# A fused scan and mixture-of-experts kernel: the order of the gate and up products, and the last down product in two row tiles

**Profiler page.** How to read it: one execution, slowest core, us unless ns; L and a number is a source line. 1 busy time by engine, 2 the same in 40 slices (tenths; PEclk the granted TensorE clock), 3 DMA queues, 4 the chain that set the end, 5 groups by cost and what they waited for, 6 DMA issues and landing times. The chain is left out here.

```text
span 191.8 us, 2730 instructions
## 1 busy us (share of the span) xinstructions
PE 180.1 (94%) x807; PEld 139.8 (73%) x807; DVE 177.0 (92%) x270; ACT 95.1 (50%) x156; POOL 159.2 (83%) x124
## 2 busy tenths in 40 slices
PE   7799896999999999999899899999999999989992
PEld 2347584886868888887778688878786778768781
DVE  1889999979699989899999999899999999999982
ACT  2499995463466695252444633434443443342310
POOL 1045899999689999899999999979999999997500
PEclk9999999999999999999999999999999999999997
DMA  6925943899958999997989997969999999992006
GB/s 188 354 79 126 385 160 105 192 224 203 229 125 200 205 227 223 341 292 241 246 186 286 227 278 182 286 154 259 269 271 280 267 240 214 225 219 53 0 9 211
DMA packets 18905, 40.58 MB, mean 212 GB/s; under 512 B 2249, under 2 KB 4618, under 8 KB 18890
## 3 DMA queue, kind: packets, MB, share of 16 engines
q1 hardware_dynamic: 14202, 25.73, 41.3%
q0 software_dynamic: 4144, 14.16, 38.9%
q10 hardware_dynamic: 544, 0.52, 0.8%
HBM read 24.80 MB, written 1.18 MB: 135 GB/s over the span
## 5 line engine op out<-in xcount | busy, mean ns | idle before, releaser
L381 POOL TENSOR_TENSOR bx<-u,bb 128x1024 f32<-128x1024 f32 x31 | 84.3, 2721 | 0.9 <-issue 0.9
L729 DVE TENSOR_TENSOR_SCAN ps<-ps,bx 128x512 f32<-128x512 f32 x64 | 74.8, 1214 | 0.3 <-POOL bx L381 0.3
L946 PE MATMUL ps<-w_r,hid 128*128 128x256 f32 (+1 forms) x272 | 64.8, 381 | 0.8 <-POOL hid L395 0.8
L884 PE MATMUL ps<-xh,wg_h 128*128 128x512 f32 x130 | 55.7, 428 | 4.6 <-DVE qs L756 4.1
L946 PEld LDWEIGHTS ps<-w_r,hid 128*128 128x128 f32 (+1 forms) x272 | 50.8, 189 | 10.8 <-issue 3.3
L572 ACT ACTIVATE th<-ps 128x512 f32<-128x512 f32 (+1 forms) x34 | 20.3, 596 | 74.7 <-PE ps L884 74.7
L884 PE MATMUL ps<-xl,wg_h 128*128 128x512 f32 x130 | 51.3, 395 | 0.0
L884 PE MATMUL ps<-xh,wg_l 128*128 128x512 f32 x130 | 51.3, 395 | 0.0
L562 ACT ACTIVATE ps<-delta,A 128x512 f32<-128x512 f32 x64 | 41.7, 684 | 4.8 <-DVE hc L740 4.8
L395 POOL TENSOR_TENSOR hid<-ag,qs 128x512 f32<-128x512 f32 (+1 forms) x26 | 39.4, 1516 | 4.1 <-DVE ag L767 3.7
L740 DVE TENSOR_TENSOR hc<-ps,cc 128x512 f32<-128x512 f32 x64 | 40.5, 676 | 0.0
(11 more groups left out here) (86 smaller groups left out, 105.5 us busy)
## 6 DMA issues: line engine op xcount, KB each, us to landing
hc<-hc POOLq DMA_DIRECT2D x23, 512.0 KB, 7.6
bb<-rows SPq DMA_DIRECT2D x32, 256.0 KB, 4.8
cc<-rows SPq DMA_DIRECT2D x32, 256.0 KB, 4.4
w_r<-w SPq DMA_DIRECT2D x17, 384.0 KB, 6.5
hc<-soft POOLq DMA_DIRECT2D x2, 512.0 KB, 6.6
out<-xt SPq DMA_DIRECT2D x3, 256.0 KB, 2.2
xt<-x SPq DMA_DIRECT2D x1, 512.0 KB, 5.3
xl<-xnT POOLq DMA_DIRECT2D x1, 512.0 KB, 7.0
```

What stands on the lines that cost most here:

```text
L381: pool.tensor_tensor(bx[:, s % 2, :, :], u[:, :, tokens(b)], bs[:, None, :].to_broadcast([P, KC, L]), ALU.mult).then_inc(bx_ready, KC)
L729: dve.tensor_tensor_scan(ps[:, DA + kc, :], ps[:, DA + kc, :], bx[:, s % 2, kc, :], 0.0, ALU.mult, ALU.add).then_inc(scanned, 1)
L884: last = pe.matmul(ps[:, bank, :], gate_up(wt, m, part * KC + kc), xs[:, kc, tokens(b)], start=kc == 0 and k == 0, stop=kc == KC - 1 and k ...
L946: last = pe.matmul(acc(b)[:, j, :], units(hid, k)[:, j * P:(j + 1) * P], w_r[0:rows_used, m % WS, 2 * KC * P:], start=first and j % 2 == 0 ...
```

**Timings so far.**

| what | before |
|---|---|
| median of 3 runs | 194.29 us |
| the profiled execution's own time | 193.64 us |
| its span | 191.8 us |
| granted TensorE clock, mean | 0.994 |
| PE busy | 180.1 us (94%) |
| DVE busy | 177.0 us (92%) |
| POOL busy | 159.2 us (83%) |
| ACT busy | 95.1 us (50%) |
| DMA, mean | 212 GB/s |

**Computes.**

```python
xn = layernorm(x)
# scan: 256 channels, 16 states
delta, B, C = split(xn @ W_xproj.T)           # 64, 16, 16
delta = softplus(delta @ W_dt.T + b_dt)
h = exp(delta * A) * h + delta * B * xn       # for each state, along the tokens
y = sum_over_states(h * C) + D * xn
# experts: 8 of width 176, top 2 by softmax, and a shared one of width 704
expert(x) = (silu(x @ Wg) * (x @ Wu)) @ Wd
out = x + y + sum(route_e * expert_e(xn)) + sigmoid(xn @ Wsg) * shared(xn)
```

**Change tried.** For 18 of the pairs (k from 8 to 32 that are whole chunks and don't follow a k in HERE) PE takes the gate product ahead of the up product, and DVE forms ag between the scans and the products with C instead of after qs. The product of DVE for the k in HERE stays after qs. For the last pair, DVE writes the two halves of the tokens to partitions 0 to 63 and 64 to 127, the 64 rows of the down weights are stored twice, and the four down products take the two row halves in turn; the two final additions both wait for all four.

```diff
+def gate_first(k):
+    return 8 <= k < NF - 1 and whole(k) and k - 1 not in HERE
...
                 if k in HERE:
                     dve.scalar_tensor_tensor(gate_rows(k), units(th, k), 1.0, gate_rows(k), ALU.add, ALU.mult)\
                        .then_inc(ag_here, 1)
-                    hidden_here(k)
                     return
...
-                dve.tensor_tensor(units(hid, k), units(ag, k), units(qs, k), ALU.mult).then_inc(hid_last, 1)
+                for i in range(2):
+                    t = slice(i * L // 2, (i + 1) * L // 2)
+                    dve.tensor_tensor(hid[i * HALF:(i + 1) * HALF, k % 2, t], ag[0:HALF, k % 2, t], qs[0:HALF, k % 2, t],
+                                      ALU.mult).then_inc(hid_last, 1)
...
-                    if last == NF - 1 and k == 0:
-                        dve.wait_ge(down_half, 1)
-                    else:
-                        dve.wait_ge(down_done, last + 1)
+                    dve.wait_ge(down_done, last + 1)
...
                     for kc in range(KC):
                         scan(k - LEAD, kc)
+                    if gate_first(k):
+                        silu(k)
                     for kc in range(KC):
                         weigh_h(k - LEAD, kc)
                 weigh_up(k)
-                silu(k)
+                if not gate_first(k):
+                    silu(k)
+                if k in HERE:
+                    hidden_here(k)
...
-                    pe.wait_ge(hid_last, 1)
+                    return down_last(k, m, b)
...
-                    if k == NF - 1 and j == 2:
-                        last.then_inc(down_half, 1)
...
+            def down_last(k, m, b):
+                pe.wait_ge(hid_last, 2)
+                for j in range(TB // 2):
+                    for i in range(2):
+                        t = TB // 2 * i + j
+                        r = slice(HALF * i, HALF * i + HALF)
+                        last = pe.matmul(acc(b)[:, t, :], hid[r, k % 2, t * P:(t + 1) * P],
+                                         w_r[r, m % WS, 2 * KC * P:], start=False, stop=True, skip_group_check=True)
                 last.then_inc(down_done, 1)
...
             for k in range(5, NF):
+                if gate_first(k):
+                    gated(k)
                 up(k)
-                if whole(k):
+                if whole(k) and not gate_first(k):
                     gated(k)
...
+    down_order = order.copy()
+    down_order[FULL, HALF:] = order[FULL, :HALF]
...
-        "w": np.concatenate([gu, down[order]], axis=2),
+        "w": np.concatenate([gu, down[down_order]], axis=2),
```

More of the change, by code:

```diff
@@ L211, in build @@
         down_done = sem("down_done")
-        down_half = sem("down_half")
         bx_ready = sem("bx_ready")
@@ L948, in down @@
                                      start=first and j % 2 == 0, stop=True, skip_group_check=True)
+                last.then_inc(down_done, 1)
+            def down_last(k, m, b):
[6 more added lines that the diff above has]
+                                         w_r[r, m % WS, 2 * KC * P:], start=False, stop=True, skip_group_check=True)
                 last.then_inc(down_done, 1)
```

**Estimate beforehand.** From the eighth unit on, three engines were taken to share the limit, with DVE at 4.62 us and PE at 4.63 us. 194.29 - 0.8 + 0.8 - 0.15 gave about 194.1 us, range 193.1 to 195.4 us.

**After the run.** Slower: a run takes 2.4% more time than it did.

The change makes the kernel slower: 198.77 us in the median of 4 runs (198.04 to 199.81) against 194.24 us, a ratio of 1.0235 with a 95% interval of 1.0199 to 1.0272. That is 4.5 us more, and outside the range of the prediction. The profiled execution took 198.24 us, its span is 196.3 us.

What follows compares the result with a forecast made beforehand.

Steps and rivals of the forecast that it cites:

- the danger: Changed units: tanh comes some 1.4 us earlier, but DVE wants it about 1.9 us earlier; PE delays reach DVE sooner.
- 0.8 us won from waits: Over the 100 us touched, some 2 us of waiting is there to win; 0.8 us of it booked as won.
- 0.8 us lost: Changed units: 0.8 us booked as lost, with tanh wanted earlier, PE delays reaching DVE sooner and products with C ending later.
- 0.15 us won at the end: Last down product: two row tiles take about 1.0 us instead of 1.99 us; additions end at 188.9 instead of 189.05.
- strongest way to slower: Thirteen changed units: late exponentials cost 1.3 us; POOL's late link pushes last gated products 0.6 us; 196.0 us without waits won.
- the two shifts: Changed units: gate product and tanh some 1.4 us earlier; DVE's wish for tanh about 1.9 us earlier (1.27 plus 0.68).
- a delay of PE would reach DVE sooner: Changed units: PE no longer stands still for qs (0.25 us), yet its delays reach DVE sooner; no size of its own.
- The exponentials arrive about 0.1 us late: Thirteen changed units without an extra DVE product: exponentials reach the next scans about 0.1 us late, +1.3 us.

**Why the prediction was wrong.**

The prediction named the danger and set it far too low: it booked 0.8 us won from waits, 0.8 us lost, and 0.15 us won at the end, for 194.1 us and at most 195.4 us. Measured were 198.77 us. Its range didn't even hold the 196.0 us of its own strongest way to slower. A unit is in what follows the work for one k, one pair of a chunk and a batch, and its length the time from its scans to those of the next; qs is DVE's product of up and the routing weight, ag its product of tanh and the gate.

**The main cause.** DVE now asks for tanh right after the scans, and in ten of the eighteen changed units tanh isn't ready there. Waiting for it rose from 4.0 us in 5 places to 7.8 us in 12, and each wait lengthened its unit by about 0.1 us more than is listed; by an estimate from these two (3.8 us, and seven waits more from k = 8 on) that is the 4.6 us by which the units grew in the traces, of which 0.7 us was won back behind the last scans. That this is DVE's place for ag, and not PE's order, was shown by running each half: with the gate product first on PE but ag still last on DVE the kernel took 194.32 us (ratio 1.0013, interval 0.9988 to 1.0039); with ag early on DVE but the up product first on PE it took 219.88 us (ratio 1.1328), with waits of 1.0 to 1.6 us for tanh in most of its moved units. The two together give 198.77 us: PE's order takes back most of what DVE's order loses, not all. The row tiles at the end, run alone, gave 193.65 us (ratio 0.9996, interval 0.9965 to 1.0027), no measurable difference.

**The step that failed: "I book 0.8 us of waits won and 0.8 us lost".** The prediction had the two shifts, gate 1.4 us earlier and ag 1.9 us earlier, and so knew that 0.5 us of slack would go. It never wrote down how much slack there was, unit by unit, nor whether tanh would really come 1.4 us earlier in each. In the first unit of a run of changed ones it came only 0.8 us earlier (1.91 us after the scans instead of 2.70 us), while the scans end after 2.34 us; in the unit with ACT's table loads it came only 0.07 us earlier. The loss falls into three kinds:

- *First unit of each run of changed ones, 1.90 us in six units.* The kernel has one bank of PSUM for the gate, so the gate product can't start until ag of the unit before has ended. Where that ag still comes last, it ends 0.1 us into the scans (in one such unit of the trace after, at 169.69 with scans that begin at 169.60); passing on, six passes, tanh and passing on again end in DVE's start at 172.14, while the scans had ended at 171.94. Such a unit is 0.31 us longer. Most of this could have been summed from the trace before: the old ag to the next scan, six passes 0.23 us apart, tanh of 0.60 us, against scans of 2.34 us. With the new order in these six units alone the kernel already took 1.0111 times as long (interval 1.0083 to 1.0140); twelve units, the same six first ones and six that follow on, took 1.0125 times (1.0095 to 1.0155), no more that can be told. It is the switch from late ag to early ag that costs, and since the unit behind each extra DVE product keeps the old order, the switch comes back every time.
- *Units behind extra work of PE, 1.37 us in k = 19 and k = 32.* PE has eight transposes more in some units and then takes 5.41 us for one (from the start of one tanh to the next, 111.17 to 116.58) where DVE takes 4.62 us; ahead of k = 32 it has sixteen. Before the change, this lateness went into the slack between tanh and a late ag, and of k = 19, 20 and 32 only k = 20 waited; now it is a wait in k = 19 too (0.67 us), and in k = 32 (0.71 us). The prediction said that a delay of PE would reach DVE sooner, and gave it no term. Not all of it comes from moving these two: with both in the old order, behind first units in the new one, they were still 0.28 and 0.29 us longer. And k = 32 gets about half of its 0.69 us back behind the last scans.
- *ACT's table loads and PE's lateness in k = 10 to 12, 1.15 us net.* Two table loads of 1.28 us and a logarithm hold ACT for 3.65 us just where the earlier ag asks for tanh: a wait of 2.20 us instead of 0.51 us. The unit is 1.72 us longer, and k = 12 gets 0.57 us back, since PE catches up meanwhile. Keeping this one unit in the old order took the wait away but showed PE's lateness in the two units behind it: in the traces only 0.44 us of the 1.15 us was won, and 0.71 us stayed. Of ACT, which is busy for half of the span, the prediction had only the exponentials, which cost nothing, and not the table loads; busy in the wrong microsecond was enough.

**"I book 0.8 us of waits won".** PE's wait for qs ahead of the first product was to vanish. In five of the first units it is now a wait for ag (3.7 us together), which comes 0.6 us after qs. From k = 8 on PE still waits 1.4 us for qs, in 6 places instead of 3; five of them are the first product of a unit that keeps the old order. Of DVE's waits only the 0.57 us of k = 12 was won. DVE was busy without a gap in most units and PE needed as long for its own work, so to start one product earlier could bring little.

**"The exponentials arrive about 0.1 us late", the strongest way to slower.** It named a loss and a wrong cause. From the rows before it took 0.28 us from the end of the first product with C to the exponential; but ACT was busy with tanh there. After the change tanh is out of the way, and in the traced unit (k = 30) the exponential starts 0.04 us after the product (172.75 + 0.68 = 173.43, start 173.47) and ends at about 174.14, 0.4 us ahead of its scan at 174.54. No scan waited for an exponential in any run. POOL's link issue (its instruction that starts the DMA of a chain) does come later, at 174.33, and POOL's gated product with it, 0.40 us into the scans instead of 0.18 us; but PE waits 0.26 us for that product at 176.67, where it waited 0.56 us before.

**The end, the last down product in two row tiles.** Forecast were 1.0 us for its passes, 0.45 us from their end to the additions, and 0.15 us won. Measured were 1.13 us for the passes instead of 1.99 us; with this part of the change alone the additions began 0.15 us after the passes, and it was 0.32 us less from the first pass to the end of the additions. The mechanism was right, the 0.45 us was too long, and the gain is within the noise of the runs.

**What to carry to other kernels.**

Before an instruction is moved to an earlier place on the engine that sets the pace, write for every unit when its operand is ready and when it will be asked for, with each engine of the chain in it; the average slack says nothing about the units in which another engine has something extra. Where an order can't be changed in all units, price the first unit after each switch by itself: a single buffer ties it to the late order of the unit before. And slack at the end of a unit is no waste: in the kernel before, some 0.7 us of it let DVE go through k = 19 with 0.1 us lost, although PE took 5.4 us where DVE takes 4.62 us.

**What was not expected of the hardware.**

A wait of DVE costs about 0.1 us more than the trace lists before the instruction: waits of 0.20, 0.67 and 2.20 us lengthened their units by 0.32, 0.78 and 2.33 us over 4.62 us (k = 30, 19 and 10). Instructions of DVE that needn't wait start 0.60 us after one that is 0.68 us long; this overlap is lost with a wait, in the traced ones from 0.19 us up.

Two row tiles made the eight passes of 64 rows 1.76 times as fast (1.99 us to 1.13 us), and their weight loads went from 1.59 us to 0.73 us. The Trainium skill, page "TensorE: Matmul & The Clock Gate", section "Part 3: Packing small matmuls — row/col tiling", says that weight loads overlap running passes only where the row group differs. The trace shows loads of the two row groups that overlap one another: eight of 0.19 us each took 0.73 us together, and 1.59 us in one row group. Whether loads of one row group never overlap its passes it can't show, as the ends of passes are modelled.
